# One-hot rows of three quads in one operation, and value products ahead of the logit reduction, in a graph attention kernel

## The edit

- The one-hot rows of a turn's three quads are made by one operation of 384 columns, in the step where its first quad's value product is made. It waits until the turn before last has been collected, and there are two buffers of three quads instead of four of one.
- The one-hot rows of the last four quads (194 to 197 in the order of work) are made in the setup and kept in `ohl`.
- In a step the value products come directly behind the key product (and the one-hot operation), ahead of the reduction and of the spreading of logits.
- `keyf`, which only the general path reads, is put at the end of the ring, and `reln` holds 792 columns instead of 784.

```diff
+FIRST_KEPT = 194
-        reln = sb("reln", [128, NT], BF16)
+        reln = sb("reln", [128, 4 * G * STREAM], BF16)
-        ohn = sb("ohn", [128, AR, 4, 32])
+        ohn = sb("ohn", [128, 2, G, 4, 32])
+        ohl = sb("ohl", [128, NQ + 2 - FIRST_KEPT, 4, 32])
+        def one_hot(f):
+            i, g = turn_of(f)
+            return ohn[:, i % 2, g, :, :] if f < FIRST_KEPT else ohl[:, f - FIRST_KEPT, :, :]
 ...
+            for f in range(FIRST_KEPT, NQ + 2):      # in the setup, behind reln
+                q = quad_of(f)
+                e.tensor_tensor(one_hot(f), reln[:, 4 * q:4 * q + 4, None].broadcast_to([128, 4, 32]),
+                                io32[:, None, :].broadcast_to([128, 4, 32]), ALU.is_equal).then_inc(vset, 1)
 ...
                 for f in plan.fronts.get(s, []):
+                    i, g = turn_of(f)
+                    if f < FIRST_KEPT and g == 0:
+                        if i >= 2:
+                            e.wait_ge(collected, quads_until(i - 2))
+                        e.tensor_tensor(
+                            ohn[:, i % 2, :, :, :],
+                            reln.rearrange("p (g t) -> p g t", g=G)[:, :, 4 * i:4 * i + 4, None].broadcast_to([128, G, 4, 32]),
+                            io32[:, None, None, :].broadcast_to([128, G, 4, 32]), ALU.is_equal).then_inc(nodes, 1)
+                for f in plan.fronts.get(s, []):
+                    i, g = turn_of(f)
+                    e.wait_ge(attn, i + 1)
                     if f >= AR:
                         e.wait_ge(collected, f - AR + 1)
-                    q = quad_of(f)
                     e.tensor_tensor(
-                        ohn[:, f % AR, :, :], reln[:, 4 * q:4 * q + 4, None].broadcast_to([128, 4, 32]),
-                        io32[:, None, :].broadcast_to([128, 4, 32]), ALU.is_equal).then_inc(nodes, 1)
+                        av[:, f % AR, :]..., kv[:, home(f), :, C:2 * C]..., bank_of(i)..., ALU.mult).then_inc(weighed, 1)
                 if s < NQ:
                     ...  # logit reduction L1192, spreading L1204, unchanged
-                for f in plan.fronts.get(s, []):
-                    i, g = turn_of(f)
-                    e.wait_ge(attn, i + 1)
-                    if f >= AR:
-                        e.wait_ge(collected, f - AR + 1)
-                    e.tensor_tensor(av..., ALU.mult).then_inc(weighed, 1)
 ...
             def collect(f, to):
                 e.wait_ge(weighed, f + 1)
-                e.wait_ge(nodes, f + 1)
+                if f < FIRST_KEPT:
+                    e.wait_ge(nodes, turn_of(f)[0] + 1)
+                else:
+                    e.wait_ge(vset, VSET["ohl"])
                 for j in range(4):
-                    last = e.matmul(to, av[:, f % AR, j * C:(j + 1) * C], ohn[:, f % AR, j, :],
+                    last = e.matmul(to, av[:, f % AR, j * C:(j + 1) * C], one_hot(f)[:, j, :],
                                     start=(j == 0), stop=(j == 3))
```

More of the change, by code:

```diff
@@ L139 @@
     ("n0f", 1), ("n0m", 3), ("kbm", 1), ("v1", 1), ("v2", 1), ("v3", 1), ("v3r", 1), ("wqs", 1), ("negb", 1),
-    ("kvi", 1), ("keyf", 1), ("reln", 1), ("pen0", 1), ("pen1", 1), ("pen2", 1), ("sel", 1), ("pen", 1),
+    ("kvi", 1), ("keyf", 1), ("reln", 1), ("ohl", NQ + 2 - FIRST_KEPT), ("pen0", 1), ("pen1", 1), ("pen2", 1), ("sel", 1), ("pen", 1),
     ("v6", 1), ("v7", 1), ("v67", 1), ("tot", 1), ("tot1", 1), ("totr", 1), ("flag", 1),
@@ L319, in build @@
         pool = sb("pool", [128, POOL])
+        keyf = ring[:, (KR + 2) * 8 * C - NT:]
         wq = sb("wq", [128, R, C])
@@ L323, in build @@
         hb = sb("hb", [128, 10, C])
-        keyf = sb("keyf", [128, NT])
         kvi = sb("kvi", [128, NT], U32)
-        reln = sb("reln", [128, NT], BF16)
+        reln = sb("reln", [128, 4 * G * STREAM], BF16)
         pen = sb("pen", [128, NW + 1, 4, G, R], BF16)
@@ L413, in build @@
         stq = room.take([2, R, QW])
+        assert room.off <= (KR + 2) * 8 * C - NT
         room = Region(pool[:, :])
@@ L926, in vector_setup @@
             e.tensor_tensor(reln[:, :].rearrange("p (q j) -> p q j", j=4),
-                            est[:, 0, 0:NT].rearrange("p (q j) -> p q j", j=4),
-                            n0f[:, 0:NQ, None].broadcast_to([128, NQ, 4]), ALU.subtract).then_inc(vset, 1)
+                            est[:, 0, 0:4 * G * STREAM].rearrange("p (q j) -> p q j", j=4),
+                            n0f[:, 0:G * STREAM, None].broadcast_to([128, G * STREAM, 4]), ALU.subtract).then_inc(vset, 1)
+            e.wait_ge(vset, VSET["reln"])
+            e.wait_ge(pset, PSET["io32"])
+            for f in range(FIRST_KEPT, NQ + 2):
+                q = quad_of(f)
+                e.tensor_tensor(one_hot(f), reln[:, 4 * q:4 * q + 4, None].broadcast_to([128, 4, 32]),
+                                io32[:, None, :].broadcast_to([128, 4, 32]), ALU.is_equal).then_inc(vset, 1)
             e.wait_ge(pset, PSET["io5"])
@@ L1178, in vector_fast @@
                 for f in plan.fronts.get(s, []):
+                    i, g = turn_of(f)
[9 more added lines that the diff above has]
+                    e.wait_ge(attn, i + 1)
                     if f >= AR:
                         e.wait_ge(collected, f - AR + 1)
-                    q = quad_of(f)
                     e.tensor_tensor(
-                        ohn[:, f % AR, :, :], reln[:, 4 * q:4 * q + 4, None].broadcast_to([128, 4, 32]),
-                        io32[:, None, :].broadcast_to([128, 4, 32]), ALU.is_equal).then_inc(nodes, 1)
+                        av[:, f % AR, :].rearrange("p (j h d) -> p j h d", j=4, d=D),
+                        kv[:, home(f), :, C:2 * C].rearrange("p j (h d) -> p j h d", d=D),
+                        bank_of(i)[:, 32 * g:32 * g + 32].rearrange("p (j h) -> p j h", j=4)[:, :, :, None].broadcast_to(
+                            [128, 4, H, D]), ALU.mult).then_inc(weighed, 1)
                 if s < NQ:
```

## The computation

```python
for r in range(R):
    mask = edge_types == r
    q = einsum('eh,khd->ekd', x[dst], W_Q[r])
    k = einsum('eh,khd->ekd', x[src], W_K[r])
    v = einsum('eh,khd->ekd', x[src], W_V[r])
    logits = where(mask, (q * k).sum(-1) / 4 + attn_bias[r], NEG)
    m = maximum(segment_max(logits, dst), NEG)
    e = where(mask, exp(logits - m[dst]), 0)
    attn = e / (segment_sum(e, dst)[dst] + 1e-12)
    out += segment_sum(attn[:, :, None] * v, dst)
h = layernorm(out @ Wo.T + bo + x) * gamma + beta
result = layernorm(x + h)
```

## The kernel as it stood

| What | us |
|---|---|
| Median of 3 runs (lowest, highest) | 1132.19 (1132.01, 1132.59) |
| The profiled execution | 1133.9 |
| Its span | 1132.1 |
| VectorE (DVE) busy | 996.3 (88%) |
| TensorE (PE) busy | 911.0 (80%) |
| GpSimd (POOL) busy | 762.7 (67%) |
| ScalarE (ACT) busy | 533.5 (47%) |
| Gathers L1371, 784 of them | 760.0 busy, 304.1 idle ahead of them |
| Key products L1170, 196 | 133.1 |
| Value products L1225, 198 | 133.6 |
| Logit reductions L1192, 196 | 132.8 |
| The span's chain of waits: DVE, PE, issue, POOL, DMA | 32%, 24%, 22%, 9%, 7% |

### Its profile

One profiled execution on the slowest core, in us unless ns is written; L12 is line 12 of the kernel. 1 busy time (PEld: TensorE's weight loads), 2 busy tenths in 40 slices (PEclk: granted clock), 3 DMA queues, 4 the chain that ended last, 5 costly groups with the idle time before them and its releaser, 6 DMA issues.

```text
span 1132.1 us, 18818 instructions
## 1 busy us (share of the span) xinstructions
PE 911.0 (80%) x5176; PEld 808.9 (71%) x5176; DVE 996.3 (88%) x1867; ACT 533.5 (47%) x977; POOL 762.7 (67%) x844
## 2 busy tenths in 40 slices
PE   7944587888888888878888887888978778887675
PEld 3523577877777877767887876887877678876665
DVE  4456798998989989899999998999989999999976
ACT  4644544554545455444555454555544344444311
POOL 0047777777777777777777777777777777777500
PEclk9976555565555556555555555556555555555555
DMA  9977666666666566656766656666566566655400
GB/s 309 370 272 230 182 207 198 190 190 177 188 182 194 174 189 195 194 169 178 194 195 191 192 158 188 195 190 190 174 196 173 146 186 176 175 177 154 142 1 13
DMA packets 120943, 209.26 MB, mean 185 GB/s; under 512 B 22797, under 2 KB 79498, under 8 KB 120606
## 3 DMA queue, kind: packets, MB, share of 16 engines
q0 software_dynamic: 37632, 102.81, 32.0%
q1 hardware_dynamic: 82194, 102.94, 29.7%
q10 hardware_dynamic: 1008, 2.25, 0.7%
HBM read 176.92 MB, written 30.99 MB: 184 GB/s over the span
## 4 chain that ended last, share of the span: by engine, by line
DVE 32%; PE 24%; issue 22%; POOL 9%; DMA 7%; ACT 4%; DVEq 2%; SPq 0%; POOLq 0%; ACTq 0%
POOL ring L1371 9%; PE pp L1507 7%; PE pp L1461 6%; DVE av L1225 4%; DVE pool L1254 4%; DVE pool L1170 4%; DVE Tt L1161 3%; PE pp L1498 3%; PE pp L517 3%; DVE LW L1192 3%; DMA qwin<-Qfast 2%; DVE Mt L1269 2%; DMA ring<-KVtab,kvi 2%; DVE pool L1293 2%; DVE pool L1150 2%
## 5 line engine op out<-in xcount | busy, mean ns | idle before, releaser
L1371 POOL DMA_INDIRECT ring<-KVtab,kvi x784 | 760.0, 969 | 304.1 <-issue 227.7
L1461 PE MATMUL pp<-qwin,pool 128*128 128x128 bf16 x2352 | 277.1, 304 | 156.7 <-ACT pool L795 84.5
L1461 PEld LDWEIGHTS pp<-qwin,pool 128*128 128x128 bf16 x2352 | 243.6, 146 | 203.7 <-ACT pool L795 112.7
L1507 PEld LDWEIGHTS pp<-ohn,av 128*128 128x128 f32 x1568 | 345.4, 324 | 32.9 <-DVE aggT L1127 31.9
L1507 PE MATMUL pp<-ohn,av 128*128 128x32 f32 x1568 | 351.8, 388 | 19.9 <-DVE aggT L1127 18.4
L1170 DVE TENSOR_TENSOR pool<-pp,ring 128x512 f32<-128x512 f32 x196 | 133.1, 679 | 49.4 <-issue 40.3
L1498 PEld LDWEIGHTS pp<-sel,pool 120*128 120x128 f32 (+1 forms) x536 | 130.1, 325 | 33.2 <-issue 31.6
L813 ACT ACTIVATE Et<-pool 120x512 f32<-120x512 f32 (+1 forms) x66 | 41.7, 632 | 226.8 <-DVE pool L1150 226.8
L1498 PE MATMUL pp<-sel,pool 120*128 120x24 f32 (+1 forms) x536 | 130.9, 395 | 20.5 <-DVE av L1225 19.2
L795 ACT ACTIVATE pool<-pool,one 128x512 bf16<-128x512 bf16 x196 | 141.5, 722 | 6.4
L791 ACT ACTIVATE pool<-rkb,npid 128x512 bf16<-128x512 bf16 x196 | 138.9, 709 | 6.5 <-PE LT L517 6.3
(11 more groups left out here) (121 smaller groups left out, 762.8 us busy)
## 6 DMA issues: line engine op xcount, KB each, us to landing
rkb<-Ktab SPq DMA_DIRECT2D x196, 128.0 KB
mk<-Mtab SPq DMA_DIRECT2D x201, 100.2 KB
qwin<-Qfast SPq DMA_DIRECT2D x196, 96.0 KB
KVtab<-pool SPq DMA_DIRECT2D x25, 640.0 KB, 5.5
ring<-KVtab,kvi POOLq DMA_INDIRECT x784
Qfast<-pool SPq DMA_DIRECT2D x21, 480.0 KB, 3.3
Qfast<-ring SPq DMA_DIRECT2D x4, 480.0 KB, 8.4
xs<-in_x_b SPq DMA_DIRECT2D x5, 320.0 KB, 4.4
```

The source lines that it names most:

```text
L1371: e.indirect_dma_start(kv[:, home(m), j, :], None, KV, bass.IndirectOffsetOnAxis(kvi[:, 4 * q + j:4 * q + j + 1], 0)).then_inc(kv_in[m % 6 ...
L1461: last = e.matmul(pp[2 + m % 2][:, j * C:(j + 1) * C], ohr[:, m % OR, j * C:(j + 1) * C], qwin[:, m % 2, k * C:(k + 1) * C], start=(k == 0 ...
L1507: last = e.matmul(to, av[:, f % AR, j * C:(j + 1) * C], ohn[:, f % AR, j, :], start=(j == 0), stop=(j == 3))
```

## A guess before measuring

The prediction took GpSimd's 784 gathers, not VectorE, to set the pace. From 1132.2 us it took 2.1 us (VectorE nearer the last gather) and 0.4 us (tail), giving 1129.7 us, range 1127.0 to 1132.6 us.

## Timing with the edit

The edit hardly moved the run time (+0.39%).

The changed kernel took 1138.7 us (median of 10 runs, 1135.77 to 1140.17), the kernel before 1133.83 us (11 runs, 1132.01 to 1136.22): a ratio of 1.0039, with a 95% interval of 1.0028 to 1.0050. The forecast was 1129.7 us, faster.

What follows compares the result with a forecast made beforehand.

Steps and rivals of the forecast that it cites:

- The gathers set the pace, and VectorE can only draw nearer to them: Whole span: GpSimd's 784 gathers, not VectorE (busy 88%), set the pace; GpSimd idles 0.3 us before nearly every gather, never longer.
- GpSimd is never held back, so its last gather starts at 1066.74 us whatever VectorE does: GpSimd's gathers: once begun, never held back by VectorE, so the last one's start stays at 1066.74 us.
- The value product's move neither wins nor costs: Value product ahead of the reduction: covers the wait for the key product as the one-hot operation did; no gain or loss.
- A merged one-hot operation takes 0.47 us for 0.60 us: One-hot rows on VectorE: one operation of 384 columns takes 0.47 us where three take 0.60 us, in 65 turns, 8.7 us.
- VectorE draws 2.1 us nearer to the last gather: Last gather lands at 1072.5 us, its key product starts at 1074.57 us; only about 2.1 us of VectorE's saving counts.
- the 9.5 us that VectorE saves: VectorE's total saving: 8.7 us from merged one-hot operations and 0.8 us from the four moved to the setup.
- The tail wins 0.4 us: After the last gather: one-hot rows kept from the setup take perhaps 0.4 us from VectorE.
- The way to the slower side: Last steps: reduction and spreading behind a value product waiting for attention weights, some 3 us later, 1133.5 us; slower by over 0.2%: 0.07.

## Looking back

### Why the prediction was wrong

The main cause of the loss: GpSimd's 784 gathers set the pace, and the change made VectorE hold them up more. A gather that begins while VectorE runs an operation with two operands in SBUF ends only 0.82 us after that operation's end. The change brought two such operations, the spreading of logits (0.66 us) and the sum Yt (0.68 us), from 1.17 us to 0.58 us apart, and it made a one-hot operation of 0.55 us out of three of 0.28 us. With the value products moved and nothing else the kernel took 0.50% more than before; with the whole change, but the one-hot operation's second operand in PSUM, where it holds nothing, 0.05% more (-0.08 to 0.19%) instead of 0.39%.

The one trace of the changed kernel does not show the full loss. In it gathers are held for 19.6 us instead of 17.5 us, and the part behind the last gather is 1.5 us shorter; but that execution was 4.6 us faster than the kernel's median. If the rest of a typical execution is as in the trace, its gathers are held for some 24 us (19.6 + 4.6). That is an estimate, not a measurement.

- *The gathers set the pace, and VectorE can only draw nearer to them.* Right. Idle time between gathers is 238.6 or 238.7 us in all eight traces (before, the change and six variants). VectorE's saved time turned into waiting: 7.5 us more idle ahead of the key products.
- *GpSimd is never held back, so its last gather starts at 1066.74 us whatever VectorE does.* This is the step that failed: in the trace of the change it started at 1068.45 us. The list of waits shows idle time ahead of an operation, and a hold lies inside the gather's duration. The row that told it was there before the change: gathers of 0.949 us in the median, up to 1.917 us, 17.5 us above 784 undisturbed ones. With the value products moved and nothing else, these became 26.2 us, and the last gather began 9.4 us later (8.7 us of holds, the rest before the first gather).
- *The value product's move neither wins nor costs.* Wrong for the same reason. Alone it cost 0.50% (0.34 to 0.66%). Gathers begin 1.25 us apart. 1.17 us apart, the two long operations cover nearly the same part of that period, and a gather held by the first brings the next to the second's end. 0.58 us apart, they cover two different parts: by estimate from these durations (0.53 + 0.55) / 1.25 = 86% of it, where it was (0.53 + 0.08) / 1.25 = 49%. The traces bear it out: behind the two, 36 gathers were held before, and 55 with the value products moved. With the sum Yt moved away from the spreading again (1.31 us apart) and the new order kept, the kernel took 0.9984 (0.9972 to 0.9997) of the time before; with the sum moved up to the spreading in the old order it took 1.0062 (1.0046 to 1.0077). So it is the spacing that costs, not the order in itself.
- *A merged one-hot operation takes 0.47 us for 0.60 us.* Right in VectorE's time (0.46 us). But alone the merging made the kernel slower by 0.20% (0.04 to 0.35%), with gathers held 6.0 us behind it instead of 1.4 us. With its column numbers read from PSUM it held none, and the kernel took 1.0005 (0.9992 to 1.0019) of the time before, not 1.0039.
- *VectorE draws 2.1 us nearer to the last gather.* It drew 0.3 us nearer: the last key product starts 7.51 us after the last gather's start, before 7.83 us. The forecast took the 9.5 us that VectorE saves as a store to draw on at the end. But VectorE's last wait over 0.1 us ahead of that product ends at 1057.34 us before and at 1058.87 us after, each time for a sum of TensorE. By then what it had saved was spent in waiting, and from there to the key product it takes 17.23 us before and 17.09 us after: 0.14 us are saved.

```profile
1057.34 0.19 DVE L1127 TENSOR_TENSOR aggT<-aggT,pp 128x32 f32 x1 [0.55 <-PE pp L1507]
```

```profile
1058.87 0.19 DVE L1145 TENSOR_TENSOR aggT<-aggT,pp 128x32 f32 x1 [0.45 <-PE pp L1531]
```

- *The tail wins 0.4 us.* Mis-sized: from the last gather to the end it is 63.9 us instead of 65.4 us. Neither merging alone (65.2) nor the order alone (65.0) gives that; with both it is 63.3 to 63.9 us in three traces (the change, the change with the operand in PSUM, and the change with the merged operation cut in three). Why is not shown.
- *The way to the slower side*, a value product that waits for the attention weights in the last steps with the spreading behind it. It happened: the value product waits 2.22 us in both kernels, and the spreading, which stood ahead of that wait, now stands behind it (1081.24 instead of 1076.29 us). It cost nothing by the end, as the tail shows. Its price was also added up wrong: 1132.2 + 3 - 0.4 is 1134.8 us, not 1133.5 us.

Left open: how the 0.39% divides between the two parts. They do not add up (0.50% and 0.20% alone, 0.39% together). That each hold moves the phase of the gathers that follow may be why; it is not shown. Nor is it shown in full why the value products' move alone costs 0.50%, and the change with the operand in PSUM, with the two long operations as near to each other, only 0.05%: in its trace 20.3 us are held, not 26.2 us, and the part behind the last gather is 2.1 us shorter than before. Cutting the merged operation into three in the same place did not help (1.0045, 1.0027 to 1.0062).

### What to carry to other kernels

Where GpSimd's indirect gathers set the pace, count the VectorE operations with two SBUF operands, how long they are and how far apart in the gathers' period; a shorter total of VectorE's time is worth nothing, and a longer single operation or two that stand apart by half a period cost. Give one operand a place in PSUM, or put operations with one SBUF operand between so that the long ones stand a period apart. And read durations, not waits alone: where the median of an operation's durations is at its least and the mean is above it, as here, look for what holds it from outside.

### What the runs showed of the hardware

- An indirect gather of 0.947 us that begins inside a VectorE `tensor_tensor` with two SBUF operands is held until 0.82 us after that operation's end. Of 432 that began in the spreading, the sum Yt or a one-hot operation with over 0.2 us to go, in all eight traces, 400 were held; the other 32 had begun within 0.04 us of the operation's start. A one-hot operation of the same shape (0.54 us) with one of its operands in PSUM held none of 22.
- Adjacent operations of this kind sometimes let the gather through between them (a gather that began in the spreading of 0.66 us at 424.42 us of the changed kernel took 1.19 us, with the sum directly behind) and sometimes hold it through all of them, up to 2.41 us. In the five traces in which the sum stands directly behind the spreading, 112 gathers began in the spreading between 0.05 us after its start and 0.13 us ahead of its end. In 109 cases the sum started 0.575 us or more behind it, and the gather passed between the two; in three it started 0.568 to 0.570 us behind, and the gather was held through both. Why so little should decide is not shown.

```profile
424.42 0.66 DVE L1235 TENSOR_TENSOR LM<-LW,pen 128x480 f32<-128x480 f32 x1
424.70 1.19 POOL L1392 DMA_INDIRECT ring<-KVtab,kvi  x1 [0.30 <-issue]
424.99 0.68 DVE L1261 TENSOR_TENSOR Yt<-pool,Tt 120x512 f32<-120x512 f32 x1
```
